# A top-one expert layer whose shared expert is moved beside its sort, scatter and gather, and GpSimd splits in pieces of 256

**Profile.** How to read it: one execution, slowest core, us unless ns; L and a number is a source line. 1 busy time by engine, 2 the same in 40 slices (tenths; PEclk the granted TensorE clock), 3 DMA queues, 4 the chain that set the end, 5 groups by cost and what they waited for, 6 DMA issues and landing times.

```text
span 3903.0 us, 45659 instructions
## 1 busy us (share of the span) xinstructions
PE 3032.5 (78%) x14864; PEld 1582.7 (41%) x14865; DVE 2268.3 (58%) x4782; ACT 1660.3 (43%) x3024; POOL 689.2 (18%) x585
## 2 busy tenths in 40 slices
PE   4999995973795787079999945789998877884993
PEld 2333332432684454033334324244334365552552
DVE  6877775597344654377777634677676443441222
ACT  2766664378021133046666612456665521210220
POOL 2221200000103532622121001211120010003003
PEclk8999997986885699579999967799999977997997
DMA  3323220021003232332322111222222014001113
GB/s 115 94 68 94 66 65 25 6 97 59 30 28 125 82 97 88 101 86 72 94 71 81 34 36 49 74 62 80 70 64 58 11 52 194 12 0 59 38 39 101
DMA packets 178772, 260.79 MB, mean 67 GB/s; under 512 B 26585, under 2 KB 146050, under 8 KB 177826
## 3 DMA queue, kind: packets, MB, share of 16 engines
q1 hardware_dynamic: 165026, 221.76, 18.4%
q0 software_dynamic: 13568, 36.72, 3.0%
HBM read 169.94 MB, written 87.65 MB: 66 GB/s over the span
## 4 chain that ended last, share of the span: by engine, by line
PE 63%; DVE 16%; ACT 8%; issue 6%; POOL 4%; DMA 2%; SPq 1%; POOLq 0%; DVEq 0%; ACTq 0%
PE psB L603 8%; PE psS L587 7%; PE psB L557 6%; PE psS L2424 4%; DVE arena L936 3%; PE psS L2390 3%; PE psB L644 2%; PE psS L1966 2%; ACT arena L735 2%; DVE arena L1720 2%; PE psB L2441 2%; PE psB L2397 2%; PE psS L1496 2%; POOL arena L2112 2%; PE psS L557 2%
## 5 line engine op out<-in xcount | busy, mean ns | idle before, releaser
L735 ACT ACTIVATE arena<-psS 128x512 f32<-128x512 f32 x1536 | 875.7, 601 | 592.2 <-PE psS L587 586.5
L936 DVE TENSOR_REDUCE arena<-psB 128x1 f32<-128x512 f32 x1196 | 792.0, 686 | 303.4 <-PE psB L557 294.5
L587 PE MATMUL psS<-arena 103*128 103x512 bf16 x1536 | 592.2, 388 | 33.9 <-ACT arena L735 25.1
L557 PE MATMUL psB<-arena 101*128 101x512 bf16 x1196 | 483.7, 406 | 90.0 <-ACT arena L726 47.8
L603 PE MATMUL psB<-arena 128*32 128x512 f32 x3072 | 417.7, 617 | 4.7 <-ACT arena L735 4.7
L936 DVE TENSOR_REDUCE arena<-psS 128x1 f32<-128x512 f32 x340 | 233.0, 685 | 76.9 <-PE psS L557 74.5
L557 PEld LDWEIGHTS psB<-arena 101*128 101x128 bf16 x1196 | 118.3, 99 | 368.1 <-DVE arena L936 205.6
L210 POOL TENSOR_TENSOR rstd<-lnA,nhalf 128x4 f32<-128x4 f32 x56 | 56.9, 1016 | 1112.5 <-DVE lnA L167 838.3
L587 PEld LDWEIGHTS psS<-arena 103*128 103x128 bf16 x1536 | 150.6, 99 | 224.1 <-ACT arena L735 141.8
L795 POOL TENSOR_TENSOR arena<-arena 128x1024 bf16<-128x1024 f32 x45 | 90.0, 2001 | 660.0 <-ACT arena L772 628.7
L2424 PE MATMUL psS<-arena 128*128 x320 | 145.1, 607 | 0.2
(11 more groups left out here) (502 smaller groups left out, 5392.4 us busy)
## 6 DMA issues: line engine op xcount, KB each, us to landing
scr_q<-arena SPq DMA_DIRECT2D x48, 384.0 KB, 2.9
scr_k<-arena SPq DMA_DIRECT2D x48, 384.0 KB, 4.0
arena<-scr_q SPq DMA_DIRECT2D x96, 192.0 KB, 2.8
arena<-scr_q SPq DMA_DIRECT2D x288, 64.0 KB, 2.7
arena<-scr_k SPq DMA_DIRECT2D x96, 192.0 KB, 3.2
arena<-scr_k SPq DMA_DIRECT2D x288, 64.0 KB, 2.9
scr_y<-arena SPq DMA_DIRECT2D x80, 128.0 KB, 1.7
arena<-in_ctxT SPq DMA_DIRECT2D x16, 512.0 KB, 3.9
```

What stands on the lines that cost most here:

```text
L557: pe.matmul(self.MB[m % len(self.MB)], self.QS[0:MAXROW, h, t * P:(t + 1) * P], self.KS[0:MAXROW, h, :], start=True, stop=True).then_inc(s ...
L587: pe.matmul(psS[:, n % self.NB, :], self.KS[0:self.USED, h, k * P:(k + 1) * P], self.QS[0:self.USED, h, :], start=True, stop=True).then_in ...
L735: a.activation(self.PT[h % (2 * HJ)][:, k, :], psS[:, n % self.NB, :], ACT.Exp).then_inc(self.s_exp, 1)
L936: v.tensor_reduce(self.nm[:, t, h:h + 1], self.MB[m % len(self.MB)], AXX, ALU.max, negate=True).then_inc(self.a_max, 1)
```

**Old kernel.**

| what | value |
|---|---|
| median of 3 runs | 3895.4 us (3892.7 to 3901.26) |
| the profiled execution's time | 3905.21 us |
| its span | 3903.0 us |
| granted TensorE clock, mean | 0.876 of full speed |
| TensorE busy | 3032.5 us (78%) |
| VectorE busy | 2268.3 us (58%) |
| ScalarE busy | 1660.3 us (43%) |
| GpSimd busy | 689.2 us (18%) |
| chain that ended last | PE 63%, DVE 16%, ACT 8%, issue 6%, POOL 4%, DMA 2% |

**Computes.**

```python
def _swiglu(x, wg, wu, wd):
    return jax.nn.silu(x @ wg.T) * (x @ wu.T) @ wd.T      # H = 256, F = 512
shared_out = _swiglu(x, shared_gate, shared_up, shared_down)
logits = x @ gate_w.T                                      # E = 8
top_id = jnp.argmax(logits, axis=-1)
xs = x * sigmoid(jnp.max(logits, axis=-1))[:, None]
def body(acc, ws):
    wg, wu, wd, e = ws
    xe = jnp.where((top_id == e)[:, None], xs, 0.0)
    return (acc + _swiglu(xe, wg, wu, wd), None)
routed_out, _ = jax.lax.scan(body, zeros, (r_gate, r_up, r_down, jnp.arange(E)))
...
x = x + shared_out + routed_out        # x was layer-normalised before L3f
```

**Modification.** L3f is written out without loops and rearranged. All statistics are taken at the start, 8 and 24 token groups at a time, and ScalarE writes the normalised tokens straight into XS. Norm, transposes, logits and routing of batches 2 to 7 run between the first 12 of the shared expert's slices, at a rate of one batch in two slices; the rank matmuls stand behind slice 1 of batch 3, and the sort is cut in five steps behind slices 13 to 16 (of 24). So the scatter can start while batches 4 and 5 of the shared expert are computed. The shared expert's batches 6 and 7 stand behind the tiles, beside the gather. The transposed tokens of six batches lie in the space of six routed experts' down weights, which are loaded as each becomes free. The tiles are 39 instead of 40, with gate and up one tile ahead of the h transposes, down one tile behind, and x transposes two ahead, on four load buffers instead of two. The rank matmuls are bfloat16. The layers' down sums, sigmoids and products keep their shapes. In the attention layers each GpSimd split of 128x1024 becomes four of 128x256.

```diff
+PIECE = 256
...
-                    q.tensor_tensor(to[1], f32, to[0], ALU.subtract)
-                    q.tensor_tensor(f32, f32, to[0], ALU.subtract).then_inc(self.rest, 1)
+                    cuts = [(k, slice(c * PIECE, (c + 1) * PIECE)) for k in range(KD) for c in range(S // PIECE)]
+                    for k, c in cuts:
+                        q.tensor_tensor(to[1][:, k, c], f32[:, k, c], to[0][:, k, c], ALU.subtract)
+                    for k, c in cuts:
+                        ins = q.tensor_tensor(f32[:, k, c], f32[:, k, c], to[0][:, k, c], ALU.subtract)
+                    ins.then_inc(self.rest, 1)
                     q.wait_ge(self.rest, base["rest"] + max(b * 2 - 1, 0) + (kind == "k") + 1)
-                    q.tensor_tensor(to[2], f32, to[1], ALU.subtract).then_inc(done, 1)
+                    for k, c in cuts:
+                        ins = q.tensor_tensor(to[2][:, k, c], f32[:, k, c], to[1][:, k, c], ALU.subtract)
+                    ins.then_inc(done, 1)
...
-            NT = B * T + E3
+            NT = B * T + E3 - 1
...
+            EARLY = B - 2
+            SLOTS = 6
...
+                self.hx, self.hT = ([self.h[:, k + u, :] for u in range(2)] for k in (0, 2))
+                flat = lambda ap: ap.rearrange("p a b -> p (a b)").rearrange("p (k s) -> p k s", s=S)
+                self.XT = [flat(self.wd[:, NF3 * (1 + b):NF3 * (2 + b), :]) for b in range(self.EARLY)]
+                self.XT += [flat(xn[:]), xnT[:]]
...
+                for e in range(self.EARLY, E3):
+                    expert(e)
+                for e in range(self.EARLY - 1):
+                    sp.wait_ge(self.h_ps, NF3 * (e + 1))
+                    expert(e)
+                sp.wait_ge(self.scat, base["scat"] + 16 * B * T)
+                for i in range(4):
+                    load(i)
+                sp.wait_ge(self.h_ps, NF3 * self.EARLY)
+                expert(self.EARLY - 1)
+                for i in range(NT):
+                    if i + 4 < NT:
+                        sp.wait_ge(self.xt_ps, base["xt_ps"] + i + 1)
+                        load(i + 4)
+                    sp.wait_ge(self.yx_sb, base["yx_sb"] + i + 1)
+                    sp.dma_start(scr_y[i * P:(i + 1) * P, :], self.yx[i % 2]).then_inc(self.y_out[i % 2], 16)
...
+                def gate_up_shared(k, f):
+                    j = k * NF3 + f
+                    if j >= 2 and (k, f) != (early, 0) and (k, f) != (early, 1):
+                        pe.wait_ge(self.h_ok, j - 1)
+                    elif j >= 2:
+                        pe.wait_ge(self.hx_ok, base["hx_ok"] + NT - 1 + f)
+                    for i, w in ((0, self.wg), (1, self.wu)):
+                        for c in range(KD):
+                            ins = pe.matmul(self.banks(self.shared(k, f))[:, i, :], w[:, c, f * P:(f + 1) * P],
+                                            self.XT[k][:, c, :], start=(c == 0), stop=(c == KD - 1))
+                    ins.then_inc(self.h_ps, 1)
...
+                def ranks():
+                    pe.wait_ge(self.slot_ok, base["slot_ok"] + 1)
+                    choice = self.M.rearrange("p n e -> p (n e)")
+                    pe.matmul(psB[:, 0, 0:B * T * E3], self.trib, choice, start=True, stop=True)
+                    pe.matmul(psB[:, 1, 0:B * T * E3], self.oneb, choice, start=True, stop=True).then_inc(self.r_ps, 1)
...
+                pe.wait_ge(self.w_in, base["w_in"] + self.N_W)
+                for b in range(2):
+                    turn_batch(b)
+                    logits(b)
+                for k in range(early):
+                    for f in range(NF3):
+                        gate_up_shared(k, f)
+                        j = k * NF3 + f
+                        if f == 0 and k:
+                            down_shared(k - 1)
+                        if j < 2 * (B - 2):
+                            (logits if j % 2 else turn_batch)(2 + j // 2)
+                        if (k, f) == (3, 1):
+                            ranks()
+                pe.wait_ge(self.slot_ok, base["slot_ok"] + 3)
+                turn_x(0)
+                turn_x(1)
+                pe.wait_ge(self.wx_in, self.N_WX)
+                e = [gate_up(0)]
+                down_shared(early - 1)
+                pe.wait_ge(self.wd_in, self.N_WD)
+                for i in range(NT):
+                    if i + 1 < NT:
+                        e.append(gate_up(i + 1))
+                    turn_h(i)
+                    if i:
+                        down(i - 1, e[i - 1])
+                    if i + 2 < NT:
+                        turn_x(i + 2)
+                gate_up_shared(early, 0)
+                down(NT - 1, e[NT - 1])
+                for f in range(1, NF3):
+                    gate_up_shared(early, f)
+                for k in range(early + 1, B):
+                    for f in range(NF3):
+                        gate_up_shared(k, f)
+                        if f == 0:
+                            down_shared(k - 1)
+                down_shared(B - 1)
...
+                def sigmoid_shared(k, f):
+                    j = k * NF3 + f
+                    a.wait_ge(self.h_ps, j + 1)
+                    if j >= self.SLOTS and k != early:
+                        a.wait_ge(self.d_ps, (j - self.SLOTS) // NF3 + 1)
+                    a.activation(self.slot_of(k, f), self.banks(self.shared(k, f))[:, 0, :], ACT.Sigmoid
+                                 ).then_inc(self.sig, 1)
...
+                q.wait_ge(self.slot_ok, base["slot_ok"] + 2)
+                q.wait_ge(self.z_out, base["z_out"] + 16)
...
+                route(0)
+                offsets(1, groups[1])
+                route(1)
+                for k in range(early):
                     for f in range(NF3):
-                        v.wait_ge(self.sig, b * NF3 + f + 1)
-                        ch.link(v.tensor_tensor(self.h[:, f, :], self.sg[f % 2], psS[:, 2 * (f % 2), :], ALU.mult))
-                        v.tensor_tensor(self.h[:, f, :], self.h[:, f, :], psS[:, 2 * (f % 2) + 1, :], ALU.mult
-                                        ).then_inc(self.h_ok, 1)
-                    if not last:
-                        self.norm.vector(v, ch, b + 1)
-                        ch.close()
-                    v.wait_ge(self.d_ps, b + 1)
-                    v.tensor_tensor(xb(b), xb(b), self.y, ALU.add).then_inc(self.x_sh, 1)
-
-                with v.Fori(0, B - 1) as b:
-                    batch(b)
-                batch(B - 1, last=True)
-                v.wait_ge(self.x_sh, B + 1)
-                self.sort(v, Chain(v, self.chain, 0, 0, c0 + B * per))
-
-                def pair(g, first=False):
-                    for u in range(2):
-                        v.wait_ge(self.sx, self.base["sx"] + 2 * g + u + 1)
-                        v.tensor_tensor(self.sg[u], self.sg[u], psS[:, 2 * u, :], ALU.mult).then_inc(self.sg_ok, 1)
-                        v.wait_ge(self.sg_ok, self.base["sg_ok"] + 2 * g + u + 1)
-                        v.tensor_tensor(self.hx[u], self.sg[u], psS[:, 2 * u + 1, :], ALU.mult).then_inc(self.hx_ok, 1)
-                    for u in range(2):
-                        v.wait_ge(self.yx_ps, self.base["yx_ps"] + 2 * g + u + 1)
-                        if not first:
-                            v.wait_ge(self.y_out[u], self.base["y_out"] + g * 16)
-                        v.tensor_scalar(self.yx[u], psB[:, 2 + u, 0:D], 1.0, None, ALU.mult).then_inc(self.yx_sb, 1)
-
-                pair(0, first=True)
-                with v.Fori(1, NT // 2) as g:
-                    pair(g)
-                with v.Fori(0, B // 2) as g:
-                    for u in range(2):
-                        b = 2 * g + u
-                        v.wait_ge(self.gath[u], self.base["gath"] + g * 16 * T + 16 * T)
-                        v.tensor_tensor(xb(b), xb(b), self.XS[:, bass.ds(b * T, T), :], ALU.add).then_inc(self.x_up, 1)
+                        j = k * NF3 + f
+                        gated(k, f)
+                        if f == 0 and k:
+                            add_shared(k - 1)
+                        if j % 2 and j // 2 + 2 < B:
+                            route(2 + j // 2)
+                        for step in {13: (0, 1), 14: (2,), 15: (3,), 16: (4,)}.get(j, ()):
+                            self.sort(v, ch, step)
...
+                gated_tile(0)
+                add_shared(early - 1)
+                for i in range(NT):
+                    if i + 1 < NT:
+                        gated_tile(i + 1)
+                    if i:
+                        copy_y(i - 1)
+                copy_y(NT - 1)
+                ready = {(early, 2): 0, (early, 3): 1, (early + 1, 0): 2, (early + 1, 1): 3, (early + 1, 2): 4,
+                         (early + 1, 3): 5}
+                for k in range(early, B):
+                    for f in range(NF3):
+                        gated(k, f)
+                        if f == 0 and k > early:
+                            add_shared(k - 1)
```

(172 more changed lines are left out.)

249 lines of the change are left out of this document (126 added, 123 removed).

**Effect.** Change in run time: -4.0%.

The changed kernel takes 3738.5 us (median of 4 runs, 3737.0 to 3743.1); the kernel before took 3895.4 us beside it. The ratio is 0.9597, with a 95% interval of 0.9581 to 0.9614: 157 us, or 4.0%, faster.

A forecast was written before the change was run, and what follows sets the result against it. TensorE was taken to bound the last layer's batches and tiles, with sort and indirect DMAs bounding two holes. Savings of 50, 46, 25 and 15 us sum to 136, less 2 for GpSimd splits: 3762 us, range 3722 to 3802.

The forecast's parts named there:

- main mechanism: Last layer: the matmuls are kept but moved into two holes of about 60 and 55 us with little TensorE work.
- the last layer's part: Last layer: savings on sort and scatter, gather, tiles and batches, summed to 136 us.
- the tiles: Last layer's tiles: from 6.9 us apiece to nearer their 6.3 us of work, and one dropped; 25 us saved.
- the batches: Six batches ahead: less waiting and a clock nearer 1.0, against VectorE loaded by routing at twice the rate; 15 us net saved.
- the wrong sign of the GpSimd splits: Attention layers: splits cut in four taken as 0 to 10 us lost, put down as 2 us lost.
- the indirect DMAs themselves bound both stretches: Last layer's two holes: bounded by the sort, GpSimd's chain of indirect DMAs (about 1 us busy apiece) and their landing.
- 50 us for sort and scatter: Between batches and tiles, TensorE waits some 55 us; about one and three quarters batches fill it, 50 us saved.
- 46 us for the gather: End of last layer: two batches inside the gather gain 52 us, less about 6 us for last sums and stores.
- The floor I had used: Last layer's tiles: 6.3 us of work per tile, which the 6.9 us period was to approach.

**Why the prediction was right in sum, and which of its terms were not.**

The forecast was 3762 us with a range of 3722 to 3802, and the time is 3738.5 us: 157 us faster where 133 were forecast. Direction, range and main mechanism held; two terms of the sum were mis-sized, one had the wrong sign. That the last layer's part came out near its forecast, 143 us where 136 were summed, is in part luck: the tiles gave 12 us less and the batches 20 us more than their terms. What then separates 133 from 157 us is mainly the wrong sign of the GpSimd splits.

**The main cause: TensorE's two empty stretches were filled.** Before, TensorE had 1.2 us of work in the 56 us between the last batch and the first tile, and none in the 56 us after the last tile, while GpSimd issued 32 indirect DMAs in each. The change puts shared-expert matmuls of the same layer into both. Holding the scatter back until the early batches were done made the layer 36.7 us longer by its trace, holding the gather back until the late batches were done 44.1 us longer, with the matmuls unchanged. The ratios of the timed runs put the whole kernel 27 and 32 us behind. So, each taken alone, the overlap with the scatter and with the gather is worth about 81 us by the traces, of the 143 us that the layer lost, and 59 us by the ratios. By the traces the sort is hidden as well, which no run tried by itself: before, TensorE had 1.2 us of work in its 11.7 us on the chain (3515.3 to 3527.0), now early slices run beside it. The forecast had 50 us for sort and scatter, where 36.7 + 11.7 = 48 were found, and 46 us for the gather, where 44 were found.

**Step that held: the indirect DMAs themselves bound both stretches and still do.** From the first scatter to the first transposes the chain takes 44 us before and after. Early matmuls end 8.4 us before the first tile can start, and in the gather TensorE ends 3 us before the last sums. The gather's issue took 48 us including the landing before and 43 after: before, six of its DMAs took about 1.9 us on GpSimd instead of 0.95. Each of the six started while VectorE was adding a gathered batch (128x1024, both inputs in SBUF) and ended 0.82 us after that addition did, as in the kernel before:

```profile
3862.68 1.23 DVE L2578 TENSOR_TENSOR X<-X,arena  x1 [4.76 <-DMA arena<-scr_y,arena]
3862.80 1.93 POOL L2509 DMA_INDIRECT arena<-scr_y,arena  x1 [0.30 <-issue]
```

With the gather held back until TensorE was done, so that VectorE again had little but these additions to do beside it, six took 1.7 to 1.9 us again and the gather 47 us. In the changed kernel VectorE has other work in between, and the additions meet the DMAs at other times: one takes 1.73 us. The additions of shared sums, with one input in PSUM, lengthened none.

**Term mis-sized: the tiles gave 13 us, not 25.** The step was that the tile's period falls from 6.9 us towards the 6.3 us in which TensorE was busy, and that one tile is dropped. The measured period is 6.66 us. The longer pipeline took the sigmoid and the products off the path, and put a new wait on it: the x transposes of tile i+2 stand last in the iteration, right ahead of the gate matmul that needs ScalarE's copy of them, so that TensorE waits 0.56 us in every tile and the matmuls behind the gap take 3.69 instead of 3.43 us. With the transposes moved to the front of the iteration the period was 5.82 us, the layer took 460.0 us instead of 489.4, and the kernel 3704.5 us (ratio 0.9490 against 0.9597). The floor I had used, 6.3 us of busy time, was itself too high: it was read from a loop with gaps, and the busy time of a matmul grows after a gap. The 13 us come from the chain: 276.4 us for 40 tiles before; after, 273.7 us less the 6.9 and 3.4 us of shared matmuls that now stand between them, so 263.4 us for 39.

**Term mis-sized: the batches gave about 35 us, not 15.** The forecast let VectorE's routing at twice the rate eat most of what is won. It did not: during the early slices until the sort TensorE was busy 91.9 of 93 us, with VectorE at 44 us, and the chain runs through TensorE alone. The 8 batches took 233 us before (29.1 each). After, the six early ones need 3261.4 to 3403.0 us plus 6.9 us for the last down sums, 148 us, and the two late ones 23.3 us each: 195 us, less 3 us for a longer start. TensorE stood idle for 26.5 of the 233 us before, 17.0 of them ahead of the down matmuls for VectorE's second product, and for about 5 of the 195 after. The rest of the difference is the same matmuls in less time, at a granted clock of 0.93 before and of 0.94 to 0.97 now; how much the clock has in it was not tried. This term and the tile term are worked out from two traces. With 48 us for sort and scatter, 44 for the gather, 13 for the tiles and 35 for the batches the sum is 140 of the 143 us that L3f lost.

**Step that failed: the GpSimd splits were expected to cost 2 us, and their pieces save about 23 us.** The step reckoned only with GpSimd's own time, which did grow, from 274 to 336 us for the three operations, and that stays off the path. What it left out is that VectorE's small operations of a maximum (a cast and a subtraction of 16 columns, and a bfloat16 copy) wait until the GpSimd operation that is running ends: the subtraction takes up to 1.92 us with operations of 2.0 us, up to 0.56 us with pieces of 0.64 us, against 0.17 us alone. TensorE waits for VectorE in the attention layers, so part of this lies on the chain of waits: up to the end of L2f the subtraction stands on it for 28.9 us before and 5.2 us after, and VectorE's maxima for 121 and 102 us. With whole splits put back into the changed kernel its time rose by 20 us (ratio 0.9647 against 0.9597); with the pieces alone put into the kernel before, it fell by 23 us (ratio 0.9942, 0.9926 to 0.9957). 138 us for L3f without the pieces and 23 us for the pieces alone give 161 us, beside 157 measured for both, so the two parts add. How the 23 us divide among the cast, the subtraction, the copy and VectorE's larger operations was not tried.

The Trainium skill, page "SBUF — State Buffer", section "Who interferes with whom", says that a VectorE instruction with two SBUF inputs contends with a GpSimd instruction that reads SBUF, that copies and casts can contend in their two-port modes, and that the one that comes second is blocked for the whole of the other's instruction. The trace agrees on the subtraction and the cast: in the kernel before, all 90 that were lengthened end within 0.05 us of the end of a GpSimd operation. The copy's mean of 711 ns beside a median of 188 ns fits too, and fell to 370 ns with the pieces. The same section says that `tensor_reduce` never contends on this chip, and the trace agrees there too: the maxima stay between 668 and 694 ns for all 1196 that read one PSUM group, beside GpSimd or not.

**The clock.** In the kernel before, the granted clock was 0.55 and 0.54 of full speed (1.2 GHz is half) in the two stretches without TensorE work, and it is 0.97 and 0.94 in them now. After the shorter gap ahead of the first tile its gate and up matmuls still took 5.96 us instead of 3.69. In the kernel before, the gate and up matmuls of the first two tiles took 9.83 us instead of 6.88. So behind the gap 2.9 us were lost before and 2.3 us are lost now: the clock ahead of the tiles is no large part of the gain.

**What stays open.** Against the changed kernel, the runs with whole splits, with the scatter held back, with the gather held back and with the transposes moved ahead differ by 20, 27, 32 and -42 us by their ratios to the kernel before. Their profiled spans differ by 25, 29, 41 and -32 us, and their plain medians by 26, 32, 41 and -34 us. The changed kernel was timed on another occasion than these four, and the kernel before took 3895.4 us beside it and 3903.9 us beside them. If the changed kernel would have grown by less than that, its ratio beside the four would have been lower, and the ratios understate the first three differences by 5 to 10 us; its interval of 0.0017 to either side (7 us) allows most of this.

Pieces of 512 save as much time as pieces of 256, with VectorE's subtraction at 522 instead of 360 ns in the mean. In one trace each, the subtraction stands on the chain of waits for 4.9 us with pieces of 512 and 5.2 us with pieces of 256, and the maxima for 104 us in both. So the longer waits with pieces of 512 fell off the chain, which fits the equal times; why they fell there isn't settled.

**What to carry to other kernels.**

Where the chain passes through a run of indirect DMAs, don't ask only how to shorten it: look for work of the same layer that depends neither on the sort nor on the gather, count its busy time against the hole, and forecast the gain as the smaller of the two. When a pipeline is deepened, look at each engine's order within one iteration, since the last item of one iteration and the first of the next can form a new wait that costs a round trip in every tile. And an operation of GpSimd off the chain can still cost time on it, through VectorE: compare the mean and the maximum of VectorE's shortest operations with the length of the GpSimd operations that run beside them.

**What the runs showed of the hardware.**

- A VectorE operation of 128x16 that takes 0.17 us alone took up to 1.92 us beside GpSimd operations of 2.0 us. GpSimd's subtraction takes 2.00 us on 128x1024, 1.09 us on 128x512 and 0.64 us on 128x256 (medians), so four pieces take 2.5 us: about 0.18 us more for each further piece.
- Four pairs of float32 matmul records that take 3.43 us when TensorE runs on took 3.69 us after a wait of 0.56 us, and 5.96 us at the first tile after 8.4 us of idle time, where the granted clock was 0.75 over 14 us.
- An indirect DMA issued by GpSimd took 0.95 us, and up to 1.93 us when it started during a VectorE addition of 128x1024 with both inputs in SBUF: where more than 0.15 us of the addition was left, it ended 0.82 us after it, in six traces. It was not lengthened by VectorE additions or products with one input in PSUM.
